# The turn of an attention tile's row maxima on TensorE, moved from behind the second pair of maxima products to behind the first

**Trace summary.** The page is one execution under the profiler, slowest core; times in us unless marked ns, Lnnn a source line. Parts: engine busy times, 40 slices in busy tenths (PEclk is TensorE's granted clock), DMA queues, the critical chain, the costliest instruction groups (busy, mean ns, idle before and its releaser), DMA issues. The chain is left out here.

```text
span 11330.3 us, 198257 instructions
## 1 busy us (share of the span) xinstructions
PE 10246.4 (90%) x69165; PEld 4962.5 (44%) x69165; DVE 8786.9 (78%) x14490; ACT 6933.2 (61%) x11181; POOL 5996.1 (53%) x10577
## 2 busy tenths in 40 slices
PE   2898998989989899899989989899898998989989
PEld 1534435344353543535335353443534435354353
DVE  7877777877778777778777787777787777777777
ACT  5656565665656756567565665756566565675655
POOL 2374463745637365472754737446374553736547
PEclk9999999999999999999999999999999999999999
DMA  2031230312313032140321303123031231313214
GB/s 66 20 77 47 55 86 25 81 38 63 79 31 87 30 68 69 36 90 32 70 56 46 93 23 75 48 55 87 25 80 38 63 78 31 87 33 67 68 39 102
DMA packets 330595, 664.52 MB, mean 59 GB/s; under 512 B 95624, under 2 KB 241160, under 8 KB 308048
## 3 DMA queue, kind: packets, MB, share of 16 engines
q1 hardware_dynamic: 329552, 651.26, 24.2%
HBM read 232.49 MB, written 71.30 MB: 27 GB/s over the span
## 5 line engine op out<-in xcount | busy, mean ns | idle before, releaser
L1006 DVE TENSOR_REDUCE R<-ps 128x2 f32<-128x640 f32 x4096 | 3230.6, 818 | 891.3 <-PE ps L730 845.8
L1216 ACT ACTIVATE R<-ps 128x512 f32<-128x512 f32 x5120 | 2871.6, 593 | 1399.0 <-PE ps L751 1001.4
L262 ACT ACTIVATE R<-R,st 128x1475 bf16<-128x1475 f32 (+1 forms) x1326 | 2077.1, 1566 | 496.0 <-DVE st L334 471.2
L323 DVE TENSOR_SCALAR_CACHE_REDUCE R<-R,st 128x1255 bf16<-128x1255 f32 (+1 forms) x1326 | 1936.7, 1461 | 18.6
L730 PE MATMUL ps<-KST,R 96*128 96x320 bf16 x8192 | 1802.1, 301 | 46.6 <-DMA R<-R 19.0
L751 PE MATMUL ps<-R,KST 104*128 104x512 bf16 x4096 | 1593.2, 391 | 85.3 <-ACT R L1216 23.5
L776 PE MATMUL ps<-R 128*32 128x512 f32 x12288 | 1664.9, 615 | 0.0
L1313 POOL TENSOR_TENSOR R<-R 128x256 f32<-128x256 f32 x1440 | 1057.8, 735 | 115.3
L1317 POOL TENSOR_TENSOR R<-R 128x256 f32<-128x256 f32 x1440 | 1046.9, 727 | 120.1
L730 PEld LDWEIGHTS ps<-KST,R 96*128 96x128 bf16 x8192 | 765.0, 99 | 736.5 <-DVE R L1006 226.4
L751 PEld LDWEIGHTS ps<-R,KST 104*128 104x128 bf16 x4096 | 395.7, 97 | 1259.0 <-ACT R L1216 945.7
(11 more groups left out here) (218 smaller groups left out, 19685.3 us busy)
## 6 DMA issues: line engine op xcount, KB each, us to landing
R<-R SPq DMA_DIRECT2D x3072, 64.0 KB, 2.4
R<-xh_in SPq DMA_DIRECT2D x136, 512.0 KB, 4.7
out_dram<-Z SPq DMA_DIRECT2D x68, 1024.0 KB, 3.9
R<-Wk SPq DMA_DIRECT2D x960, 64.0 KB, 2.0
Wk<-Wk SPq DMA_DIRECT2D x960, 64.0 KB, 2.0
R<-xa_in SPq DMA_DIRECT2D x36, 1024.0 KB, 10.0
R<-xb_in SPq DMA_DIRECT2D x36, 1024.0 KB, 11.7
R<-sr_in SPq DMA_DIRECT2D x32, 1024.0 KB, 5.5
```

The lines of the kernel that those rows point to most:

```text
L262: e.activation(junka[:, 0:o2 - o1], xc[:, o1:o2], ACT.Sign, bias=mid, scale=-1.0, accum_out=ca[i]).then_inc(md_ca, 1)
L323: e.tensor_scalar(junk[:, 0:o1 - o0], xc[:, o0:o1], mid, None, ALU.is_le, ALU.add, accum_out=cv[i]).then_inc(md_cv, 1)
L1006: e.tensor_reduce(MX[(4 * u + s4) % 2][:, blk_, h0:h0 + 2], ps[:, 2 + 2 * bq:4 + 2 * bq, 0:320], axis=AX.X, op=ALU.max).then_inc(mx, 1)
L1216: e.activation(PB[:, t % 2, w, :], ps[:, w % 2, :], ACT.Exp).then_inc(ex, 1)
```

**Starting point.**

| what | value |
|---|---|
| time, median of 3 | 11346.42 us (11345.75 to 11351.52) |
| the profiled execution's time | 11331.6 us |
| its span | 11330.3 us |
| its granted TensorE clock, mean | 0.971 |
| TensorE matmul (PE) busy | 10246.4 us, 90% |
| TensorE weight load (PEld) busy | 4962.5 us, 44% |
| VectorE (DVE) busy | 8786.9 us, 78% |
| ScalarE (ACT) busy | 6933.2 us, 61% |
| GpSimd (POOL) busy | 5996.1 us, 53% |

**Task.**

```python
q = (x_flat @ q_w + q_b).reshape(b, n, NUM_HEADS, D).transpose(0, 2, 1, 3)
...
k = jnp.concatenate([k1, k2], axis=1)      # 256 + 64 keys
v = jnp.concatenate([v1, v2], axis=1)
...
scale = D ** (-0.5)
attn = jax.nn.softmax(jnp.einsum('bhqd,bhkd->bhqk', q, k) * scale, axis=-1)
out = jnp.einsum('bhqk,bhkd->bhqd', attn, v)
out = out.transpose(0, 2, 1, 3).reshape(b, n, c)
out = out @ proj_w + proj_b
return out.transpose(0, 2, 1).reshape(b, c, h, w) + x
```

**Modification.** In a tile's sequence on TensorE, the four transposes of `lay_max(t + 1)` are issued after the first score product and the first pair of maxima products, ahead of the second score product, and no more after the second pair. ScalarE's place for the copy of the turned rows stays behind its second exponential.

```diff
                     if w < 8 and ahead < NT:
                         maxima(ahead // 4, ahead % 4, w)
-                    if w == 1 and t and t + AHEAD - 1 < NT:
+                    if w == 0 and t and t + AHEAD - 1 < NT:
                         lay_max(t + AHEAD - 1)
                     if w in WEIGHS and t:
                         weigh(t - 1, WEIGHS.index(w))
```

**Outcome.** New time over old: 0.9956, so close to no change.

The changed kernel took 11298.08 us (median of 5, 11294.72 to 11305.32) against 11348.23 us before (median of 5, 11345.75 to 11351.52). The ratio is 0.9956, with a 95% interval of 0.9942 to 0.9971: 50 us, or 0.44%, less. In a later session the kernel before took 11345.70 us (median of 9, 11333.76 to 11356.74); the ratios of the experiments with several runs are against that.

What follows compares the result with a forecast made beforehand. TensorE was taken to set the attention's pace, with VectorE capping the gain. 24 or 25 tiles x 0.16 us x 16 images = 63 us, plus a little, against losses: 60 us less, 11286 us, likely 11262 to 11326.

Steps and rivals of the forecast that it cites:

- There is a hole, and part of the turn goes into it: TensorE's attention tile, before the second score product: about 0.18 us idle; the turn starts there, third score product 0.18 us earlier.
- VectorE's first reduction caps the gain at 0.14 to 0.18 us a tile: Third pair of maxima needs that reduction, done near 5606.3 against the pair's start at 5606.55: room for 0.14 to 0.18 us.
- 24 or 25 tiles x 0.16 us x 16 images: Attention tiles that gain, about five of 30 gaining nothing because the reduction is late already: 63 us.
- its deduction: Unsized losses where VectorE's small operations meet GpSimd's at another phase, set against 63 us and a little; forecast 60 us less.
- Its inputs are ready: Moved turn in each tile: the maxima it reads, split in the tile before, are ready; no size of its own.
- The way to the slower side: VectorE's copies slip behind GpSimd, each tile waits 0.43 us at the third pair: 11386 us; slower by over 0.2%: 0.08.

**Why the prediction held, and where its terms were off.**

The main cause of the 50 us: in each steady attention tile TensorE stood between the first pair of maxima products and the second score product, whose bank ScalarE had not yet freed, and then did the four transposes of the turn as work of its own, 0.32 us, ahead of the third pair. With the turn in the hole the third score product comes 0.26 us earlier. The third pair, and all behind it, comes only 0.16 us earlier, since VectorE's first reduction holds it. Plain tiles went from 9.04 to 8.88 us, those with query projection from 10.00 to 9.84. Over 25 steady steps in each of 16 images that is 52.9 us in the two traces. Leaving out three of the four transposes in the old place took 0.17 us of work off TensorE and gave the same 8.88 and 9.84 us. Leaving them out in the new place gave nothing more, so in the new place the turn costs no time.

- **There is a hole, and part of the turn goes into it: right, but the hole was mis-sized.** Forecast was an idle of 0.18 us, a second score product 0.14 us later and the third one 0.18 us earlier. Measured: the second product moved from 0.54 to 0.69 us behind the first pair, as forecast, but the third from 1.45 to 1.19 us, which is 0.26. The forecast took 0.36 us for a pair of maxima products, read from a pair with the turn behind it. With a score product behind it a pair holds TensorE for 0.28 us, so 0.26 of the 0.54 us were idle. The error did not reach the time, because the price of a tile was taken from VectorE's cap.
- **VectorE's first reduction caps the gain at 0.14 to 0.18 us a tile: right, and tested.** The third pair moved from 1.68 to 1.51 us behind the first. After the change its weight load waits for the reduction in each of the 27 tiles of a stretch of 260 us, where it did so in 6 before. Halving VectorE's copy in front of that reduction left 9.04 us as it was in the kernel before, and took the changed kernel from 8.88 to 8.77 in the plain tiles of the first half of an image. With that cap out of the way the move gives 0.27 us, the whole hole.
- **"24 or 25 tiles x 0.16 us x 16 images": the number of tiles was mis-sized.** The forecast took about five tiles of 30 as gaining nothing, by the number of short and long waits in an image. By the steps between projections, 17 steps of an image gain 0.16 us, an early one 0.29 (by the copies of the value sums), and eight hardly gain: six long ones 0.06 (9.34 to 9.28) and two of 9.2 us none. 17 x 0.16 + 0.29 + 6 x 0.06 is 3.4 us for an image, 54 us in all, where the forecast had 63 before its deduction. (The 52.9 us above are for 25 of these 26 steps.) The two of 9.2 us stand right behind the tiles with query projection. There the projection's weight load waited 0.34 us for GpSimd's divisions before and waits 0.49 us after, so what TensorE gained it lost again in that wait; what holds GpSimd up there was not tested.
- **"Its inputs are ready": right in plain tiles, wrong in the long ones, and without a price there.** In the long tiles VectorE's second small operation on the maxima took 0.67 us in place of 0.18, beside GpSimd's multiplication, and the moved turn waited for it. But the long tiles took the same 9.28 us with the turn in its old place and three of its transposes left out, where nothing waits early. What holds them is the reduction behind the same small operation: the third pair starts 1.91 us behind the first, and 1.96 before, when it was the first of the two operations that was held (0.72 us). That such tiles hardly gain was forecast.
- **The way to the slower side did not come.** It was that the later second pair would hold VectorE up and make every tile wait 0.43 us more at the third pair. The third pair does wait now, but as the end of the gain and not as a loss: its weight load shows 0.36 us of idle, TensorE itself stands for about 0.1 us, and the pair starts earlier than before. The 0.43 us were such an idle of a weight load too; in the long tiles of the kernel before TensorE itself stood for 0.29 us there.
- **Not foreseen:** the wait for the loads of the queries at tile 6. In the two profiled executions it took back 19.7 of the 52.9 us. With these loads issued earlier it vanished from both kernels and gave 38 us before and 29 us after the change. So it is a cost of both, which scatters from image to image and from run to run. Whether the change makes it longer is open: the medians say no, while the tile took 11.4 to 11.5 us in the two traces with the slower plain tiles and 12.0 to 12.7 in the four with the faster ones. Open too is how much of the distance between 53 us in the steady tiles and 50 us in the medians belongs to it and to the last tiles of an image, which were 5.7 us longer in the profiled execution after.

**What to carry to other kernels.**

Look between two instructions of the engine that sets the pace for a wait on a buffer that another engine frees, and ask which independent work now done a little later has its inputs ready by then; what it gains is at most the hole's length, not the work's (here 0.26 us, with 0.32 us of work moved). Before counting on it, find the next wait downstream that the instructions behind run into: here it was 0.16 to 0.17 us away, and that was the gain. It caps other ways of freeing TensorE in that place as well. Read the length of a hole or a wait from the starts of the products, not from the idle time of the weight load, which was 0.36 us where TensorE stood for 0.1. And take the time that a product holds the engine from a place where the same kind of instruction follows it. Count the tiles that gain by their measured step, class by class, since tiles that another engine already holds gain little or nothing.

**What the runs showed of the hardware.**

VectorE's small operation of two SBUF inputs (L1014, 128x16) takes 0.18 us alone, about 0.27 in most tiles and 0.72 where it started beside a GpSimd multiplication. It then ended with that multiplication. In the kernel before:

```profile
5651.87 0.72 POOL L1317 TENSOR_TENSOR R<-R 128x256 f32<-128x256 f32 x1
5651.91 0.72 DVE L1014 TENSOR_TENSOR R<-R 128x16 bf16<-128x16 f32 x1
```

The reductions from PSUM beside the same kind of GpSimd work stay at 0.80 to 0.83 us. The Trainium skill, "SBUF — State Buffer", in its section "SBUF: two separate sides", says that GpSimd and a VectorE operation with two SBUF inputs take an exclusive lock on one pair of ports, and that the loser waits for the whole instruction. The trace agrees: started at 5651.91, the VectorE operation ended at 5652.63, 0.04 us after GpSimd's (5652.59).

A wait of TensorE of 1.3 to 2.4 us for a DMA can be followed by some microseconds at a lower granted clock (0.70 to 0.73 over windows of 3 us, a value group at 1.94 us in place of 1.06), and that adds about 1.6 us to the tile (13.58 us with a wait of 2.10, and 11.54 with a wait of 1.65 and no lower clock). It does not always follow: in one image a wait of 2.16 us had no slow group behind it (step 12.05 us), in another 1.32 us had one (12.80 us). So such a wait can cost its own length alone, or about 1.6 us more.
